# An eight-core transformer sandwich on Trainium2: the prologue as one ring of single-bank jobs, packed denominators, and four-tile values in the first attention

**Profile.** The page is one execution under the profiler, slowest core; times in us unless marked ns, Lnnn a source line. Parts: engine busy times, 40 slices in busy tenths (PEclk is TensorE's granted clock), DMA queues, the critical chain, the costliest instruction groups (busy, mean ns, idle before and its releaser), DMA issues.

```text
span 2300.2 us, 46452 instructions; the slowest of 8 cores (2287.4 to 2300.3 us)
## 1 busy us (share of the span) xinstructions
PE 2083.4 (91%) x15781; PEld 842.5 (37%) x15781; DVE 1214.6 (53%) x2054; ACT 1340.8 (58%) x1401; POOL 522.3 (23%) x953
## 2 busy tenths in 40 slices
PE   4789999997899999899999999999887889999995
PEld 2322332223344444444433333333333334444442
DVE  4467777757774355213445556555535677445213
ACT  2158888873674334302389999999973465027402
POOL 2114445446421120002200000000005551130002
PEclk9899999989999999999999999999998999999998
DMA  7221111133567542221133333233230457732236
GB/s 204 41 63 38 45 45 44 50 114 97 159 220 248 202 111 69 69 74 24 20 75 93 95 95 93 88 98 97 67 73 6 138 165 237 241 104 78 78 100 216
DMA packets 155963, 239.96 MB, mean 104 GB/s; under 512 B 38388, under 2 KB 81684, under 8 KB 155608
## 3 DMA queue, kind: packets, MB, share of 16 engines
q1 hardware_dynamic: 115992, 180.87, 26.0%
q0 software_dynamic: 39744, 56.13, 9.7%
HBM read 184.76 MB, written 41.94 MB: 99 GB/s over the span
## 4 chain that ended last, share of the span: by engine, by line
PE 65%; DVE 10%; ACT 9%; issue 9%; POOL 4%; DMA 2%; DVEq 0%; ACTq 0%; SPq 0%; POOLq 0%
PE psA L1236 11%; PE psA L1278 8%; PE psB L1278 8%; ACT pbuf L2124 5%; PE psB L1845 5%; PE psB L1236 5%; PE psA L788 4%; PE psA L1894 4%; PE psB L1907 3%; PE psB L826 2%; ACT pbuf L1029 2%; PE psA L340 2%; PE psB L1918 2%; DVE rden L2022 2%; PE psA L741 2%
## 5 line engine op out<-in xcount | busy, mean ns | idle before, releaser
L2124 ACT ACTIVATE pbuf<-psA,negb 128x1024 bf16<-128x1024 f32 x512 | 528.8, 1134 | 23.4 <-PE psA L1894 21.8
L1029 ACT ACTIVATE pbuf<-psA,nb 128x1024 bf16<-128x1024 f32 (+1 forms) x320 | 295.6, 987 | 64.9 <-PE psA L788 64.1
L1236 PE MATMUL psA<-xT,wb 128*128 128x512 bf16 x1408 | 316.2, 382 | 12.4 <-ACT hbuf L1534 6.3
L1278 PE MATMUL psA<-wb,hbuf 128*128 128x512 bf16 x896 | 232.3, 379 | 0.5 <-DVE s_ss L1490 0.5
L1278 PE MATMUL psB<-wb,hbuf 128*128 128x512 bf16 x896 | 231.9, 379 | 0.0
L1894 PE MATMUL psA<-qpair,kpair 64*128 64x512 bf16 x1024 | 199.9, 385 | 18.3 <-ACT pbuf L2124 12.9
L1236 PEld LDWEIGHTS psA<-xT,wb 128*128 128x128 bf16 x1408 | 137.4, 98 | 178.6 <-issue 20.0
L1907 PE MATMUL psB<-pbuf,v_km 128*32 128x512 bf16 x2048 | 195.2, 382 | 0.7 <-ACT pbuf L2124 0.6
L710 POOL DMA_DIRECT2D rB<-rdn x256 | 132.7, 526 | 181.9 <-DVE rdn L973 179.2
L951 DVE TENSOR_SCALAR pbuf<-pbuf 128x1024 bf16<-128x1024 bf16 (+1 forms) x320 | 131.5, 415 | 80.3 <-ACT pbuf L1029 80.0
L1236 PE MATMUL psB<-xT,wb 128*128 128x512 bf16 x640 | 146.4, 382 | 3.8 <-ACT hbuf L1534 3.8
(11 more groups left out here) (248 smaller groups left out, 3024.8 us busy)
## 6 DMA issues: line engine op xcount, KB each, us to landing
wb<-wq_scr SPq DMA_DIRECT2D x144, 256.0 KB, 2.6
wq_scr<-wb POOLq DMA_DIRECT2D x128, 256.0 KB, 4.9
wraw<-w1t SPq DMA_DIRECT2D x32, 512.0 KB, 5.1
wraw<-w2t SPq DMA_DIRECT2D x32, 512.0 KB, 5.6
al_wf<-wupt SPq DMA_DIRECT2D x64, 256.0 KB, 2.8
al_wf<-wdnt SPq DMA_DIRECT2D x64, 256.0 KB, 2.8
wraw<-wupt SPq DMA_DIRECT2D x32, 512.0 KB, 5.2
wraw<-wdnt SPq DMA_DIRECT2D x32, 512.0 KB, 5.5
```

Of the source, the lines that this page charges most:

```text
L1029: e.activation(k.pbuf[it.e % NP0][:].rearrange("p (h c) -> p h c", c=512)[:, :, it.off:512], slot.rearrange("p (h c) -> p h c", c=512)[:, ...
L1236: mm = e.matmul(ff_pair(k, hc)[:, th * 512:(th + 1) * 512], f.wb[(p * 64 + 2 * hg + c // 4) % NW][:, (c % 4) * 256 + hx * 128:(c % 4) * 25 ...
L1278: return e.matmul(ff_bank(k, tt), f.hbuf[:, hc * 1024 + tt * 128:hc * 1024 + (tt + 1) * 128], w[:, (hc % 2) * 512:(hc % 2 + 1) * 512], sta ...
L2124: e.activation(k.pbuf1[n % NP1][:], k.psA[:, (n % 2) * 1024:(n % 2 + 1) * 1024], AF.Exp, scale=1.0, bias=k.negb[j % 2][:]).then_inc(k.s["a ...
```

**Starting point.**

- median of the runs shown (3): 2406.28 us
- the lowest and the highest of them: 2306.18 and 2454.64 us
- the profiled execution: 2302.11 us
- its span, slowest core; all cores: 2300.2 us; 2287.4 to 2300.3 us
- mean granted TensorE clock of the cores: 0.974 to 0.979 of full speed

**Task.**

```python
x = x + _layernorm(_L0_attn_ref(_layernorm(x), ...))   # latent attention, 16 heads, causal
x = x + _layernorm(_L0_ffn_ref(_layernorm(x), ...))    # quantised, 1024 -> 4096 -> 1024
x = x + _layernorm(_L1_attn_ref(_layernorm(x), ...))   # plain attention, 16 heads, full
x = x + _layernorm(_L1_ffn_ref(_layernorm(x), ...))    # ternary weights, GELU
# in the first attention, y = layernorm(x):
c_q, c_kv = y @ W_DQ, y @ W_DKV                # 1024 -> 256
Q = [c_q @ W_UQ, rope(c_q @ W_QR)]             # 64 + 32 channels a head
K = [c_kv @ W_UK, rope(y @ W_KR)]              # the rotated part is shared by the heads
V = c_kv @ W_UV
weights = softmax(clip(Q K^T, -80, 80) / sqrt(96)), causal; attn = weights V; out = attn @ W_O
```

**Modification.** Three edits that come together.

1. **The prologue.** A list `k.l0p`, made by `l0_prologue`, now sets one order for PE, DVE and ACT: transposes (`T`) and 68 jobs of one bank each. A job waits for the job six before it, whose bank it takes (`psA` has four of them, `psB` two). The queries, keys, values and rotary queries of a quarter (`q`, `k`, `v`, `rc`, `rs`) stand between the products of the next quarter. The rotary key and its twin are one product of 64 output rows (`kr`), and their rotation works on 32 rows. All values but four pieces go to ACT, in pieces of 512 columns. The later weights are requested at tiles 2 to 6 rather than 7 to 15, and SP copies the first pair's operands by quarters.
2. **Denominators.** Each step now has 8 matmuls of 128 columns rather than 4 of 256. The four groups of 32 output rows are four groups of 128 queries, and the two heads take 16 rows each: the ones stand in 16 of 32 columns of the weights, and zeros in the others. So they lie as 128x128, one reciprocal takes them, and 4 DMAs that read each row four times spread them. This holds in both attentions.
3. **Values of the first attention.** The product is four matmuls of 32 output rows rather than two of 64.

The core of the diff:

```diff
-    for nq in range(4):
-        add("r", "v_i", g=0, nq=nq)
-    for h in range(2):
-        add("q", "a_i", j=0, half=h)
-    for h in range(2):
-        add("k", "v_i", j=0, half=h)
-    for kc in range(NT):
-        add("v", "a_i" if kc % 2 == 0 else "v_i", kc=kc)
...
+JOBS = (("dq", 0), ("T", 0), ("rc", 0), ("rs", 0), ("dq", 1), ("T", 1), ("q", 0), ("k", 0), ("dkv", 0), ("T", 2),
+        ("v", 0), ("v", 1), ("v", 2), ("dkv", 1), ("T", 3), ("v", 3), ("v", 4), ("v", 5), ("kr", 0), ("v", 6), ("v", 7))
...
+def l0_prologue():
+
+    order = [("T", 0, t) for t in range(4)]
+    order += [("dq", 0, 0), ("dq", 0, 1), ("T", 0, 4), ("dkv", 0, 0), ("T", 0, 5), ("dkv", 0, 1), ("T", 0, 6),
+              ("kr", 0, 0), ("T", 0, 7)]
+    for nq in range(1, 5):
+        for kind, x in JOBS:
+            if kind == "T":
+                if nq < 3:
+                    order.append(("T", nq, 4 * nq + 4 + x))
+            elif kind in ("dq", "dkv", "kr"):
+                if nq < 4:
+                    order.append((kind, nq, x))
+            else:
+                order.append((kind, nq - 1, x))
+    plan, jobs, counts = [], [], {"a_pre": 0, "v_pre": 0}
+    for kind, nq, x in order:
+        p = Kern()
+        p.kind, p.nq, p.x = kind, nq, x
+        if kind != "T":
+            p.n = len(jobs)
+            act = kind in ("dq", "q") or (kind == "v" and (nq < 3 or x % 2 == 0))
...
+def l0_job_bank(k, p):
+
+    return (k.psA[:, p.n % 6 * 512:(p.n % 6 + 1) * 512] if p.n % 6 < 4 else
+            k.psB[:, (p.n % 6 - 2) * 512:(p.n % 6 - 1) * 512])
...
+def den_spread(dst, src, c):
+
+    return dict(out=dst[:, c * 128:(c + 1) * 128],
+                in_=src[32 * c:32 * c + 32, :].unsqueeze(1).broadcast_to([32, 4, 128]))
...
-        if t >= 7 and t % 2:
-            dst, src, dd = late.pop(0)
-            e.dma_start(out=dst[:], in_=k.h[src]).then_inc(k.s["w_at" if late else "w_av"], 16)
-
...
+        if t in late:
+            dst, src, sem = late[t]
+            e.dma_start(out=dst[:], in_=k.h[src]).then_inc(k.s[sem], 16)
...
-        for q in range(4):
-            for half in range(2):
-                row = 64 * (q // 2) + 32 * half
-                e.dma_start(out=k.rB0[g % 2][row:row + 32, (q % 2) * 256:(q % 2 + 1) * 256],
-                            in_=k.rdn0[g % 2][32 * q:32 * q + 32, :]).then_inc(k.s["d_rb0"], 16)
+        for c in range(4):
+            e.dma_start(**den_spread(k.rB0[g % 2], k.rdn0[g % 2], c)).then_inc(k.s["d_rb0"], 16)
...
+    def job(p):
+        kind, nq, x = p.kind, p.nq, p.x
+        if p.n >= 6:
+            l0_wait_job(e, k, k.l0j[p.n - 6])
+        bank, c = l0_job_bank(k, p), slice(nq * 512, (nq + 1) * 512)
+        if kind in ("dq", "dkv", "kr"):
+            if nq == 0 and x == 0:
+                e.wait_ge(k.s[{"dq": "w0_ld", "dkv": "w0_kv", "kr": "w0_kr"}[kind]], 16)
+            e.wait_ge(k.s["v_tp"], 4 * nq + 4)
+            wt, lo, step, m = {"dq": (k.w_dqb, x * 128, DLAT, 128), "dkv": (k.w_dkvb, x * 128, DLAT, 128),
+                               "kr": (k.w_krb, 0, 64, 64)}[kind]
+            for ch in range(8):
+                mm = e.matmul(bank[0:m, :], wt[:, ch * step + lo:ch * step + lo + m],
+                              k.lnT0[:, ch * S + nq * 512:ch * S + (nq + 1) * 512],
+                              start=(ch == 0), stop=(ch == 7))
             mm.then_inc(k.s["t_pre"], 1)
...
+        lat = "dq" if kind in ("rc", "rs", "q") else "dkv"
+        for lk in range(2):
+            l0_wait_job(e, k, l0_job(k, lat, nq, lk))
...
-        for hh in range(2):
-            mm = e.matmul(pv[hh * 64:(hh + 1) * 64, it.off:512],
-                          k.v0[:, kc * D + j * 128 + hh * 64:kc * D + j * 128 + (hh + 1) * 64],
+        for q in range(4):
+            hh = q // 2
+            mm = e.matmul(pv[q * 32:(q + 1) * 32, it.off:512],
+                          k.v0[:, kc * D + j * 128 + q * 32:kc * D + j * 128 + (q + 1) * 32],
                           p[:, hh * 512 + it.off:(hh + 1) * 512], start=it.first, stop=it.last)
...
-        for q in range(4):
-            h, part = q // 2, q % 2
-            lo, end = max(it.off, part * 256), (part + 1) * 256
-            if lo < end:
-                mm = e.matmul(k.psB[32 * q:32 * q + 32, 1024 + lo - part * 256:1280], k.ones64[:, 0:32],
-                              p[:, h * 512 + lo:h * 512 + end], start=it.first,
-                              stop=(it.f["kc"] == 4 * it.f["qb"] + (3 if part else 1)))
+        diag = it.f["kc"] - 4 * it.f["qb"]
+        for h in range(2):
+            for c in range(max(diag, 0), 4):
+                mm = e.matmul(k.psB[32 * c:32 * c + 32, 1024:1152], k.ones64[:, 16 - 16 * h:48 - 16 * h],
+                              p[:, h * 512 + c * 128:h * 512 + (c + 1) * 128],
+                              start=it.first and h == 0, stop=h == 1 and diag == c)
...
-        c = (part - 1) * 128
-        e.reciprocal(k.rdn0[g % 2][:, c:c + 128], k.psB[:, 1024 + c:1152 + c]).then_inc(k.s["v_r0"], 1)
+            e.wait_ge(k.s["d_rb0"], 64 * (g - 1))
+        e.reciprocal(k.rdn0[g % 2][:], k.psB[:, 1024:1152]).then_inc(k.s["v_r0"], 1)
...
-            todo += [(g, 1), (g, 2)] + [None] * 8 + [(g, 3), (g, 4)]
+            todo += [(g, 1)] + [None] * 8 + [(g, 3), (g, 4)]
...
-        for q in range(4):
-            mm = e.matmul(k.psB[32 * q:32 * q + 32, 512:768], k.ones64[:, 0:32], p[:, q * 256:(q + 1) * 256],
-                          start=(kc == 0), stop=(kc == 15))
+        for h in range(2):
+            for c in range(4):
+                mm = e.matmul(k.psB[32 * c:32 * c + 32, 512:640], k.ones64[:, 16 - 16 * h:48 - 16 * h],
+                              p[:, h * 512 + c * 128:h * 512 + (c + 1) * 128],
+                              start=(kc == 0 and h == 0), stop=(kc == 15 and h == 1))
...
-            c = (part - 1) * 128
-            e.reciprocal(k.rden[:, c:c + 128], k.psB[:, 512 + c:640 + c]).then_inc(k.s["v_rc"], 1)
+                e.wait_ge(k.s["d_rb"], 64 * g)
+            e.reciprocal(k.rden[:], k.psB[:, 512:640]).then_inc(k.s["v_rc"], 1)
```

342 lines of the change are left out of this document (165 added, 177 removed), and 1 row of the table SEMS.

**Forecast.** No engine was full in the prologue; PE bound the first attention, ACT the second, partly through waits for reciprocals. Gains of 38 + 20 + 12 = 70 us took 2302 to 2232 us, range 2195 to 2297.

**After the run.** New time over old: 0.963, so faster.

The changed kernel takes 2230.1 us (median of four runs, 2228.8 to 2443.1), the kernel before, on the same chip, 2365.3 (2306.2 to 2454.6); the upper ends are executions in which a die ran at a lower clock, and the ratio leaves them out. It is **0.963, with a 95% interval of 0.957 to 0.970**: faster. The profiled execution took 2230.6 us, against 2302.1 before; the forecast was 2232.

What follows compares the result with a forecast made beforehand.

Steps and rivals of the forecast that it cites:

- The three gains: Forecast savings by stage: prologue 38 us, first attention 20, second attention 12.
- 38 forecast: Prologue: first score at 105 us instead of 142.6, gain 38, bounds 28 to 47.
- 19 and 19: Prologue: 19 us for each of the two quarters with transposes that follow the first quarter.
- 15 and 6: Prologue's end: 15 us for the quarter without transposes, 6 us for the last jobs.
- the upper bound: Prologue ending at 115 us, gain 28: costly hand-overs, or quarters starting late for want of the later weights.
- Rival C: Prologue: engines still take turns or late weights hold the second quarter; gain 18, total 2252 us; chance 0.15.
- Rivals A and B: Denominators: small matmuls have a 27 ns floor, 2291 us, chance 0.14; load plus matmul binds PE, 2349 or 2405, chance 0.05.
- the step that failed: First attention: four-tile values and packed denominators together gain 20 us, bounds 8 and 32.
- 128 x 0.12 = 15.4: First attention, four-tile values: 128 changes of tile shape at 0.12 us each saved, 15.4 us less PE work.
- netted the rest to +2: First attention: 18 us raised to 20 for ACT's idle time at block ends, less loss from ACT's near-equal pace.
- 5 - 2 forecast: First attention, packed denominators: about 5 us less standing for reciprocals, less 2 for extra pieces on the diagonal.
- 12 for 17.9: Second attention: one reciprocal fewer per block removes nearly all PE's 17.6 us of standing; 12 us taken as gain.

Runs made afterwards that it cites:

- e6: Changed kernel with denominator matmuls cut again, to 64 columns (16 a step): first attention 358.6 us, second 550.4.
- e2: Changed kernel with first attention's values in two tiles of 64 rows, second attention's reciprocal computed twice: first attention 364.0 us, second 559.5.
- e11: Changed kernel with late weights and DVE's tile 7 copy reordered, first attention's key and rope units moved: first attention 340.1 us, whole 0.963 of before.
- e3: Changed kernel with first attention's denominators as before, second attention's spread in eight transfers of 16 rows: first attention 358.9 us, second 540.4.
- e5: Changed kernel with only denominator matmuls back at 256 columns; one reciprocal, four transfers stay, output wrong: first attention 350.5 us, second 533.5.
- e1: Changed kernel with denominators in both attentions and first attention's values as before, new prologue kept: 2272.9 us, 0.987 of before.

**Why the prediction was right, and where it was not.**

The three gains and their places were as told, and the total fell 2 us from the forecast. That it fell so near is in part luck: two terms were off by 9 and 6 us in opposite directions.

- **The prologue** (38 forecast; 36.3 from core 7 before to core 0 after, 36 to 39 by the medians) came as told. The quarters' first products on core 0 start at 49.45, 68.06 and 84.66, so 18.6 and 16.6 where 19 and 19 stood, and 14.0 and 7.6 follow for 15 and 6. The first quarter was to end at 46. On core 0 it ended 3.4 later, by the timing of the late weights, which the text had put into the upper bound; the clock was 0.93 from 28 on, not above 0.95 (0.98 on the cores whose wait was 2.98 us). Rival C, a ring that does not flow, is out.
- **Small denominators** cost their columns: a group of 16 spans 0.40 and is followed by scores after 0.33 us, as eight large ones were. Rivals A and B are out, and e6 shows that 27 ns is no floor: 13 ns and then 8 are reached. The rule cited beside rival A (Trainium skill, "TensorE: Matmul & The Clock Gate", Wait — 56ns, not 53.3ns?) gave 0.40 us for the group, by an estimate of 16 times 25 ns; on tiles of 32 columns, four of them in turn, this case measured 0.21, and the measurement decides.
- **First attention: the step that failed**, 20 for 11.4. The change of shape is saved, 0.34 to 0.23 us, as forecast. (As far as this goes the trace agrees with the Trainium skill, "TensorEngine Tiling (Array Packing)", Key Properties: a change of tiling mode drains the engine.) But 128 x 0.12 = 15.4 was counted as time of the stage, and the stage got 10.4 (e2). The 2.08 us a pair of the earlier trace rows was taken for the pace of the whole stage; away from units it was 2.01 already, held by the exponentials, and there PE's saving is worth nothing. The sum netted the rest to +2: ACT's 59 us at block ends, less the coupling to ACT. ACT's wait for scores fell to 47.9 only. What else held the stage was the place of the units (e11), which appeared in no row of the prediction; in the trace before, the units waited 6.8 us, easily passed over, and ACT stood 0.3 to 1.8 us behind each key or rope unit that met denominators.
- **Packed denominators, first attention**: 5 - 2 forecast, 5.3 measured by e3. By e5 it is 8.4 for the reciprocal and POOL's transfers less 3.1 for the shape. The 5.3 and the values' 10.4 do not add: taken back together (e1) they are 13.3.
- **Second attention: the other mis-sized term**, 12 for 17.9, just inside its own bound of 18. By the ladder the reciprocals were worth 11.1, near the 12 that 17.6 us of standing was to give; what is missing is the 6.3 of the transfers on SP, costed at nothing because only POOL's queue was looked at. (e2 values a wait of PE in full, so the 11.1 may hide a part that the transfers held back as well.)

**What to carry to other kernels.**

A wait at a block's end that stops both the feeding and the pacing engine is worth most of its length, up to all of it where nothing else holds the block back; and every queue that the block's end uses has to be costed, not only the one that shows the longest wait. An edit that saves time per step is worth it only in the steps in which the next engine does not set the pace already, so look at the start-to-start distances on both engines in several places of the stage, not in one. Extra work on the feeding engine does most harm where two pieces of it meet in one step, so spread it. And a stall of which a part stays the same whatever is done about its named cause has a second cause in a program order.
